# Causal grouped-query attention: an identity matmul ahead of each maxima matmul, a first exponential at the start, and the second chunk's high half moved forward

### Which function is being tuned?

```python
h = _rmsnorm(hidden_states, ln1_w)
q = (h @ Wq).reshape(b, s, H, HD)        # H = 16 heads of HD = 8
k = (h @ Wk).reshape(b, s, HKV, HD)      # HKV = 4
v = (h @ Wv).reshape(b, s, HKV, HD)
q, k = _apply_rope(q, cos, sin), _apply_rope(k, cos, sin)
k, v = jnp.repeat(k, rep, axis=2), jnp.repeat(v, rep, axis=2)
scores = jnp.einsum('bqhd,bkhd->bhqk', q, k) / np.sqrt(HD).astype(np.float32)
scores = jnp.where(causal[None, None], scores, jnp.finfo(scores.dtype).min)
attn = jax.nn.softmax(scores, axis=-1)
ctx = jnp.einsum('bhqk,bkhd->bqhd', attn, v).reshape(b, s, H * HD)
attn_out = ctx @ Wo
```

### Which lines change?

A helper `keep_streaming` issues matmuls with the identity as weights and the 256 columns of the constant `pick_q` as data. They write the first 256 columns of the PSUM bank that the next event will overwrite, and nobody reads them. There is one ahead of each of the 640 maxima matmuls, two ahead of each turn, and eight ahead of the first turn. On ScalarE an exponential of one column is issued as the first instruction of the block; it writes a tile that is overwritten later. The conversion of the second chunk's high half moves from the end of ScalarE's opening to just behind the third chunk's last raw copy, two copies earlier.

```diff
--- before.py
+++ after.py
@@ -1597,6 +1597,11 @@
         def bank_of(u):
             return M.ps[:, 5 + u % 3, :]
 
+        def keep_streaming(bank, n, columns):
+            for _ in range(n):
+                nc.tensor.matmul(bank[:, 0:columns], M.identH[:, :], pick_q[:, :, :].rearrange("p r c -> p (r c)"),
+                                 start=True, stop=True)
+
         def events_pe(pe, a, e):
             for u in range(a, e):
                 what, bank = EVENTS[u][0], bank_of(u)
@@ -1614,6 +1619,7 @@
                 elif what == "top":
                     _, i, t, m, j = EVENTS[u]
                     c, n = ITEMS[i]
+                    keep_streaming(bank, 1, 2 * P)
                     if t == c * TPC and m == 0 and j == 0:
                         pe.wait_ge(picked, max(PICKS[PICK_OF[c, n] + 1], PICKS[PICK_OF[c, -1] + 1]))
                     w, rows = top_width(t, m), slice(j * Q4, (j + 1) * Q4)
@@ -1621,6 +1627,7 @@
                                      start=True, stop=True).then_inc(full, 1)
                 elif what == "turn":
                     i = EVENTS[u][1]
+                    keep_streaming(bank, 8 if i == 0 else 2, 2 * P)
                     pe.wait_ge(mt_ready, i + 1)
                     for y in range(TPC):
                         last = nc.tensor.transpose(bank.bitcast(F16)[:, y * P:(y + 1) * P],
@@ -1814,6 +1821,8 @@
 
             @block.scalar
             def _(act):
+                act.wait_ge(w_in, 16 * len(loads))
+                nc.scalar.activation(o[:, 0, 0:1], sixteen[:, 0:1], ACT.Exp)
                 high_act(act, 0)
                 act.wait_ge(vproj, 1)
                 nc.scalar.activation(v[:, :, :, 0:HD], M.ps[:, 4, :].rearrange("p (t j d) -> p t j d", t=NT, d=HD), ACT.Copy
@@ -1827,7 +1836,8 @@
                         picks_act(act, u, upto)
                         raw_act(act, c, m)
                         u = upto
-                high_act(act, 1)
+                        if c == 2 and m == 1:
+                            high_act(act, 1)
                 for S in range(NS):
                     upto = max(u, UPTO[S])
                     picks_act(act, u, upto)
```

### What does the profiler show before the change?

How to read it: one execution, slowest core, us unless ns; L and a number is a source line. 1 busy time by engine, 2 the same in 40 slices (tenths; PEclk the granted TensorE clock), 3 DMA queues, 4 the chain that set the end, 5 groups by cost and what they waited for, 6 DMA issues and landing times. The chain is left out here.

```text
span 2195.1 us, 35568 instructions
## 1 busy us (share of the span) xinstructions
PE 1929.5 (88%) x13775; PEld 809.6 (37%) x13775; DVE 1558.8 (71%) x2761; ACT 1204.1 (55%) x1652; POOL 336.3 (15%) x211
## 2 busy tenths in 40 slices
PE   5996455999999999999999999996999889986897
PEld 2665342333333333333333333333222222224565
DVE  5565976777676767767777777766787898873666
ACT  2232115776676766667766676543345677763222
POOL 2000003331312212222122121003300000000210
PEclk8565777999999999999999999997566899985999
DMA  1000000000000000000000000001000000000000
GB/s 51 2 2 12 0 21 20 1 1 1 1 1 1 1 1 1 1 1 1 1 1 1 1 1 1 1 1 53 1 1 1 1 1 1 1 1 12 19 22 26
DMA packets 11005, 14.76 MB, mean 7 GB/s; under 512 B 2016, under 2 KB 8928, under 8 KB 10336
## 3 DMA queue, kind: packets, MB, share of 16 engines
q1 hardware_dynamic: 10848, 12.61, 1.8%
HBM read 11.56 MB, written 1.05 MB: 6 GB/s over the span
## 5 line engine op out<-in xcount | busy, mean ns | idle before, releaser
L1239 DVE TENSOR_TENSOR ca_acc<-ca_acc,ca_prob 128x1024 f32<-128x1024 f32 x480 | 633.5, 1320 | 90.0 <-ACT ca_prob L1186 56.6
L1186 ACT ACTIVATE ca_prob<-ps,ca_shift 128x1024 f32<-128x1024 f32 x512 | 542.0, 1110 | 154.4 <-PE ps L1119 153.7
L1129 PE MATMUL ps<-ca_prob,ca_v 128*64 128x512 f32 x2048 | 503.4, 613 | 0.0
L1771 ACT ACTIVATE gq_prob<-ps 128x1024 f32<-128x1024 f32 (+3 forms) x320 | 272.2, 896 | 157.4 <-PE ps L1742 84.9
L1111 PE MATMUL ps<-ca_qhh,ca_kT 128*128 128x512 f16 x1024 | 274.3, 387 | 36.7 <-ACT ca_prob L1186 32.2
L1675 DVE TENSOR_REDUCE gq_part<-ps 128x1 f32<-128x512 f32 x384 | 241.0, 683 | 48.2 <-PE ps L1620 46.5
L1620 PE MATMUL ps<-gq_k,gq_qall 32*128 32x512 f16 (+3 forms) x640 | 201.9, 415 | 32.6 <-DVE gq_part L1675 21.1
L1129 PEld LDWEIGHTS ps<-ca_prob,ca_v 128*64 128x64 f32 x2048 | 126.1, 138 | 263.8 <-issue 258.4
L1065 POOL TENSOR_TENSOR ca_rnorm<-ca_norm,ca_minus_half 128x16 f32<-128x16 f32 x32 | 115.2, 3599 | 573.8 <-DVE ca_norm L1037 573.8
L1762 PE MATMUL ps<-gq_prob,gq_v 128*32 128x512 f32 (+3 forms) x1280 | 187.4, 665 | 0.3 <-ACT gq_o L1777 0.2
L1119 PE MATMUL ps<-ca_qlo,ca_kT 64*128 64x512 f16 x1024 | 159.8, 391 | 0.0
(11 more groups left out here) (275 smaller groups left out, 2456.6 us busy)
## 6 DMA issues: line engine op xcount, KB each, us to landing
mx_wgu<-in_mx_wgu SPq DMA_DIRECT2D x8, 256.0 KB, 2.6
ca_w<-in_ca_w SPq DMA_DIRECT2D x1, 1536.0 KB, 5.9
la_masks<-in_la_masks SPq DMA_DIRECT2D x1, 1040.0 KB, 5.1
x<-in_x SPq DMA_DIRECT2D x4, 256.0 KB, 3.5
gq_cos<-in_gq_cos SPq DMA_DIRECT2D x1, 1024.0 KB, 5.2
gq_sin<-in_gq_sin SPq DMA_DIRECT2D x1, 1024.0 KB, 7.0
mx_wd<-in_mx_wd SPq DMA_DIRECT2D x8, 128.0 KB, 2.5
out<-x SPq DMA_DIRECT2D x4, 256.0 KB, 2.3
```

The source lines that it names most:

```text
L1129: last = nc.tensor.matmul(psO[c % 2][j * DH:(j + 1) * DH, :], v[n % 2][:, kt, j * DH:(j + 1) * DH], prob[:, G % HELD, j, :], start=(kt == ...
L1186: nc.scalar.activation(prob[:, G % HELD, :, :], psS[G % 2], ACT.Exp, bias=shift[:, 0:1], scale=1.0 / (K_UP * Q_UP)).then_inc(probs, 1)
L1239: nc.vector.tensor_tensor(a, a, prob[:, G % HELD, :, :], ALU.add).then_inc(added, 1)
L1771: nc.scalar.activation(prob[:, S % HELD, :, a:CH], psS[S % 2][:, :, a:CH], ACT.Exp, scale=SC).then_inc(probs, 1)
```

### How long did it take before?

| what | value |
|---|---|
| time, median of 3 runs | 2202.39 us (2196.37 to 2211.92) |
| the profiled execution's own time | 2196.95 us |
| its span | 2195.1 us |
| mean granted TensorE clock of the span | 0.869 of full speed |
| TensorE matmul busy | 1929.5 us, 88% |
| VectorE busy | 1558.8 us, 71% |
| ScalarE busy | 1204.1 us, 55% |
| GpSimd busy | 336.3 us, 15% |

### Did it help?

The edit cost 6.0% of the run time.

The changed kernel takes 2335.61 us (median of 4 runs), the kernel before 2201.23 us beside it. The ratio is 1.0597, 95% interval 1.0554 to 1.0639: 134 us slower. (One of the four runs, at 2388.45 us and a mean clock of 0.855 against 0.878 to 0.879, was in a slow state; the ratio leaves it out.)

A forecast was written before the change was run, and what follows sets the result against it. The prediction took the causal attention's bound to change with TensorE's granted clock. Clock gain, fast-stretch charge, turns and small gains summed as -33 + 9 + 4 - 4 = -24 us, giving 2178 us, range 2146 to 2208.

The forecast's parts named there:

- the price of an identity matmul: Causal attention: 256 added columns at full clock cost the step from 277 to 390 ns, 0.113 us.
- Mostly hides behind reductions: Fast stretch, 405 maxima: 46 us of added TensorE time mostly hides behind reductions of 683 ns; a fifth charged, 9 us.
- The clock: Slow stretch, some 235 maxima: at the fast pace each saves 0.21 us, 50 us together; two thirds counted, 33 us.
- The way to a slower end: Clock stays at half speed; 235 slow-stretch maxima pay 0.226 us each, 53 us: about 2264 us; slower by over 1%: 0.18.
- its 0.02: Fast stretch of the causal attention: the charge per identity matmul, from 9 us over 405 maxima.
- The small parts: 38 matmuls ahead of turns cost 4 us; earlier high half and first exponential without table load gain 4 us together.

### Why was the prediction wrong?

The forecast was 2178 us with a range of 2146 to 2208 us; the kernel takes 2335.61 us, 134 us slower than before.

**The main cause, outright:** each added identity matmul uses all 128 rows of TensorE and stands between maxima and score matmuls that use 32 rows each and had been running side by side, four starts within 0.01 us. In the timeline of the changed kernel the one kind starts 0.21 to 0.54 us behind the other and never beside it. At full clock a single identity matmul takes 0.21 us and the maxima matmul behind it 0.32 us, one after the other; TensorE is busy for 40 of 40 us and paces the stage, 0.79 us for each maxima matmul instead of 0.59 at full clock. With the same 640 matmuls grouped in fours the kernel took 2219.01 us, with them cut down to the 32 rows of the maxima matmul behind them 2229.31 us, and without them 2199.47 us.

**The step that failed most: the price of an identity matmul.** The prediction took it as the step from 256 to 512 columns of a maxima matmul, 0.113 us. That is right for columns in a running stream, and eight in a row did take 0.11 us each. A single one between 32-row matmuls took 0.21 us at full clock and 0.33 us at half clock, made the 512-column maxima matmul behind it take 0.32 us instead of 0.22, and took the overlap of its neighbours besides. The earlier trace rows say "32*128 32x512" for the maxima, and the weights of the added matmul are the identity on all 128 rows, but the price has no term for this difference.

**"Mostly hides behind reductions": wrong for a matmul of this price.** Only a fifth was charged for the fast stretch, 9 us, since VectorE was the limit there with 38.30 of 40 us. By the pace of the maxima the added matmuls cost about 0.20 us each there, some 90 us for the 459 maxima behind 1,720 us. At 0.21 us and 0.1 us more for the change back they no longer fitted beside the 35.71 of 40 us that TensorE had been busy, and the limit passed from VectorE to TensorE. At the price that the prediction had in mind they hide in part: cut down to 32 rows, a single one took 0.12 us, and all 640 cost 30 us more than none, 0.05 us each.

**The clock: some gain, but not where it was counted.** 33 us were expected from a higher clock in the slow stretch, from about 1,530 to 1,720 us: two thirds of 50 us, which are 235 maxima at 0.21 us, the 0.80 us of a maxima matmul at clock 0.56 less the 0.59 us at 1.00. That the added matmuls would bring the clock up there was an estimate of the author. No run shows the saving: from 1,560 to 1,720 us each maxima matmul took 1.12 us in the changed kernel, and with the identity matmuls in fours 0.78 us (205 in 160 us) at a mean clock of 0.81, against 0.80 us before. In the kernel before the four windows of 40 us from 1,560 to 1,720 us read 0.50, 0.62, 0.72 and 0.59, and in the changed one 0.50, 0.60, 0.57 and 0.62. (VectorE was busy for 25.22, 32.20, 31.00 and 29.49 us in these windows of before.)

Behind 1,720 us the clock did hold at 1.00 without a dip until 2,080 us, where the kernel before had a mean of 0.95 up to 1,960 us. By 1,720 us the kernel before had passed 265 of the 640 maxima and the changed one only 179, so more of the work ran at full clock: over the attention the mean rose from 0.79 to 0.86, which is some 35 us less at half clock, in a stage that grew by 130 us. Why the clock stayed down from 1,560 to 1,720 us, no run shows.

One run did have a higher clock there: with the identity matmuls in fours two windows of the slow stretch came up to 0.96 and 1.00, though that kernel is still 17 us behind the one before. With 32 instead of 256 columns in each identity matmul most of the stage stayed at 0.50, and the kernel took 2465.4 us. With 256 columns the clock was 1.00 from 1,720 to 2,080 us; by the profile TensorE was busy 40 of 40 us in both kernels, and in the one with 256 columns also while the clock read 0.60. What the clock follows, no run shows.

**The way to a slower end: right condition, too small a price.** For a clock that stayed down in the slow stretch the prediction named 2264 us, at 0.226 us for each identity matmul there. The clock did stay down until 1,720 us; the price was 0.32 us there, and at full clock it was some 0.2 us where the prediction kept its 0.02.

**The small parts.** A table load of 1.28 us stood ahead of the first exponential, at 1528.01 us of the kernel before; in the changed one it stands at 1507.74 us, at the start of the block. The cost of the matmuls ahead of the turns (4 us) and the gain from the first exponential and the earlier high half (4 us) cancelled in the forecast's sum, and without the 640 matmuls they measure together as -2.6 us, ratio 0.9982 (0.9954 to 1.0011): no difference that can be measured. They weren't tried one by one.

### What carries over to other kernels?

Before adding a matmul to a stream, compare its rows with its neighbours': between matmuls of 32 rows that overlapped, one of 128 rows cost its columns (0.11 us for 256), about 0.1 us at each change, and the overlap. Where such filler is wanted, try several together (2219.01 us here, against 2335.61 us one by one), or filler on the rows of its neighbours (2229.31 us). "Hidden behind VectorE" can hold only as far as TensorE has idle time in that very stretch, here 4.29 of 40 us, counted with the overlap that the filler destroys.

### What did the runs show of the hardware?

Cutting a filler matmul from 256 to 32 columns made the kernel 130 us slower (2465.4 against 2335.61 us), with the granted clock at 0.50 for most of the stage. A busy share of 40 of 40 us in the profile stood beside a clock of 0.50 in one kernel and of 1.00 in another, so the busy share alone doesn't tell which clock is granted.

A weight load was hidden behind a matmul on the same rows: eight identity matmuls on all rows, with loads of 0.10 us each, followed each other every 0.11 us, and a maxima matmul, with a load of 0.09 us, started 0.12 us behind an identity matmul of 256 columns on the same 32 rows. At a change from 128 to 32 rows the load did not start early: behind the identity matmul of all 128 rows at 1802.67 us the load for the maxima matmul started only 0.21 us after that matmul's start, when the maxima matmul itself did, and about 0.1 us was lost. Whether the load alone makes this 0.1 us, the traces don't show.
